# Waking products that read the program's constant of ones in place of a zeroed tile

## The edit

The tile `zeros`, its memset and its semaphore are gone. The waking products read `ones`, a view of the program's constant of 1.0 in bfloat16: one column, spread to 512 columns with a step of zero. Their number, shape and bank stay as they were; their result is still read by nobody.

```diff
-STEPS = ("zeros", "half", "bsum", "gb0", "affsum", "rowsum", "parent", "keep", "diag", "mask0", "root")
+STEPS = ("half", "bsum", "gb0", "affsum", "rowsum", "parent", "keep", "diag", "mask0", "root")
...
-        zeros = sb("zeros", 512, mybir.dt.bfloat16)
+        ones = nc.const_aps.tensor(1.0, [128, 512], mybir.dt.bfloat16)
...
-
-            dve.memset(zeros[:], 0.0).then_inc(done["zeros"], 1)
...
-            pe.wait_ge(done["zeros"], 1)
-            for i in range(N_WARM):
-                mm(bank[N_BANKS - 1][:], zeros[:, 0:128], zeros[:], True, True)
+            for _ in range(N_WARM):
+                mm(bank[N_BANKS - 1][:], ones[:, 0:128], ones, True, True)
```

## What the kernel has to compute

```python
h = relu(einsum('ts,bsh->bth', adj, x @ Wg0 + bg0))
h = relu(einsum('ts,bsh->bth', adj, h @ Wg1 + bg1))
for p in range(1, 5):                       # windows of p positions
    nw = 128 // p
    last = lstm_last(Wih[p-1], Whh[p-1], bih[p-1], bhh[p-1], h[:, :nw*p].reshape(-1, p, 128))
    h[:, arange(nw)*p + p-1] = last
x = layernorm(x + h)

Q, K, V = x @ Wq + bq, x @ Wk + bk, x @ Wv + bv
s = where(adj == 0, -1e9, Q @ K.T * 128**-0.5 + adj * alpha)
refined = softmax(s) @ V @ Wo + bo + x
delta = gamma * (adj @ refined - refined)
x = layernorm(x + refined + delta * is_parent)
```

## The kernel as it stood

| | |
|---|---|
| time, median of 3 runs | 119.53 us (118.97 to 121.83) |
| the profiled execution's own time | 119.03 us |
| span of its slowest core, core 5 | 117.2 us (cores: 116.0 to 117.2) |
| TensorE busy | 109.1 us, 93% of the span |
| VectorE, ScalarE, GpSimd busy | 91.4, 80.6, 23.5 us |
| the eight products of zeros | each 609 to 634 ns, first at 1.2 us, last at 4.2 us |
| memset of the zeros | one, 272 ns, at 0.9 us |
| granted TensorE clock, mean by core | 0.989 to 0.999 |

### One profiled run, no edit

The page is one execution under the profiler, slowest core; times in us unless marked ns, Lnnn a source line. Parts: engine busy times, 40 slices in busy tenths (PEclk is TensorE's granted clock), DMA queues, the critical chain, the costliest instruction groups (busy, mean ns, idle before and its releaser), DMA issues.

```text
span 117.2 us, 2198 instructions; the slowest of 8 cores (116.0 to 117.2 us)
## 1 busy us (share of the span) xinstructions
PE 109.1 (93%) x765; PEld 100.7 (86%) x765; DVE 91.4 (78%) x269; ACT 80.6 (69%) x209; POOL 23.5 (20%) x35
## 2 busy tenths in 40 slices
PE   5959999999989999999999999999999999999940
PEld 2649998897879999998999999979979999999930
DVE  0022655799999799898999979868889999978981
ACT  4004139897898897938576785689387989888850
POOL 1000304045070400002040000000225025403870
PEclk9999999999999999999999999999999999999995
DMA  3897996000000000000000000000000000000064
GB/s 86 203 194 186 360 352 223 17 0 0 0 6 6 0 0 0 0 6 0 0 0 0 0 6 0 0 0 0 0 0 6 0 3 0 3 6 0 0 216 142
DMA packets 3610, 5.92 MB, mean 50 GB/s; under 512 B 528, under 2 KB 2064, under 8 KB 3472
## 3 DMA queue, kind: packets, MB, share of 16 engines
q1 hardware_dynamic: 3456, 5.66, 16.7%
q10 hardware_dynamic: 144, 0.13, 0.5%
HBM read 4.74 MB, written 1.05 MB: 49 GB/s over the span
## 4 chain that ended last, share of the span: by engine, by line
PE 64%; DVE 14%; ACT 9%; DMA 5%; POOL 3%; issue 1%; SPq 1%; DVEq 0%
PE bank L724 62%; DMA weight_xT_sb<-weight_x_t 5%; ACT gate L552 3%; POOL hidden_lo L384 2%; DVE cell L654 2%; DVE y L694 1%; PE bank L796 1%; ACT h1T L533 1%; PE bank L733 1%; POOL rstd L478 1%; DVE final L667 1%; DVE mixing L601 1%; DVE state_hi L667 1%; DVE state_lo L639 1%; ACT gate L538 1%
## 5 line engine op out<-in xcount | busy, mean ns | idle before, releaser
L552 ACT ACTIVATE gate<-bank,gate_bias 128x256 f32<-128x256 f32 (+2 forms) x92 | 41.4, 527 | 10.4 <-PE bank L724 10.3
L724 PE MATMUL bank<-state_hi,wih_hi 128*128 128x256 f32 (+2 forms) x92 | 27.0, 317 | 0.0
L724 PE MATMUL bank<-state_hi,wih_lo 128*128 128x256 f32 (+2 forms) x92 | 26.0, 305 | 0.0
L478 POOL TENSOR_TENSOR rstd<-rstd,neg_half 128x2 f32<-128x2 f32 x16 | 11.1, 703 | 40.9 <-DVE rstd L408 40.9
L724 PEld LDWEIGHTS bank<-state_hi,wih_hi 128*128 128x128 f32 x92 | 17.4, 189 | 1.6 <-DVE state_lo L639 0.3
L724 PEld LDWEIGHTS bank<-state_hi,wih_lo 128*128 128x128 f32 x92 | 17.4, 189 | 0.4
L724 PE MATMUL bank<-state_lo,wih_hi 128*128 128x256 f32 (+2 forms) x92 | 16.5, 310 | 0.0
L538 ACT ACTIVATE gate<-cell 128x256 f32<-128x256 f32 (+2 forms) x26 | 12.1, 475 | 5.3 <-DVE cell L659 3.5
L724 PEld LDWEIGHTS bank<-state_lo,wih_hi 128*128 128x128 f32 x92 | 13.3, 189 | 0.7 <-DVE state_lo L639 0.3
L724 PE MATMUL bank<-hidden_hi,whh_hi 128*128 128x256 f32 (+1 forms) x44 | 12.4, 305 | 0.0
L724 PE MATMUL bank<-hidden_hi,whh_lo 128*128 128x256 f32 (+1 forms) x44 | 11.9, 294 | 0.0
(11 more groups left out here) (94 smaller groups left out, 227.0 us busy)
## 6 DMA issues: line engine op xcount, KB each, us to landing
x<-wih_t SPq DMA_DIRECT2D x4, 256.0 KB, 8.8
x_sb<-x SPq DMA_DIRECT2D x1, 1024.0 KB, 9.9
out<-y SPq DMA_DIRECT2D x8, 128.0 KB, 2.6
weight_xT_sb<-weight_x_t SPq DMA_DIRECT2D x3, 256.0 KB, 7.3
mixed_probT<-whh_t SPq DMA_DIRECT2D x3, 256.0 KB, 7.1
third_sb<-third SPq DMA_DIRECT2D x1, 448.0 KB, 8.1
weight_xT_sb<-weight_x_t SPq DMA_DIRECT2D x1, 192.0 KB, 3.5
first_sb<-first ACTq DMA_DIRECT2D x1, 128.0 KB, 3.7
```

Of the source, the lines that this page charges most:

```text
L478: ins = tt(columns_of, columns_of, neg_half[:, 0:b - a], ALU.pow)
L552: act.activation(gate_tile(n, gate), gate_psum(n, gate), ACT.Tanh, bias=gate_bias[:, w:w + 1], scale=(1.0 if gate == GG else 0.5) * (1.0 i ...
L724: return nc.tensor.matmul(dst, lhsT, rhs, start=start, stop=stop)
```

## On the chip

The edit cost 1.0% of the run time.

| | before | after |
|---|---|---|
| median of six executions | 119.25 us (118.61 to 121.83) | 120.14 us (119.35 to 120.58) |
| ratio of the times, 95% interval | | 1.0102 (1.0065 to 1.0139) |
| mean of all six | 119.87 us | 120.06 us |
| executions of 120 us or more | 2 of 6 | 4 of 6 |
| profiled execution, its slowest core | 119.03 us, 117.2 us | 120.19 us, 118.4 us |

So the ratio says 1.0% slower, and the means of all six say hardly slower at all (1.002).

A forecast was written before the change was run, and what follows sets the result against it. TensorE, busy for 93% of the span, was taken as the bound. Of 0.32 us direct gain, 0 to 0.32 us counted, likeliest some 0.2; 0.3 was taken off 119.53 us: 119.2 us, range 118.6 to 119.9.

The forecast's parts named there:

- No new wait appears, the products start 0.32 us earlier: Kernel start: without the memset and TensorE's wait, the eight waking products begin near 0.87 us instead of 1.19 us.
- A step-zero read keeps the pace: Waking products: reading one column over and over keeps them some 0.42 us apart.
- On core 3 the gain passes down the unbroken run: Core 3, products without a gap: the 0.32 us passes down as far as the first x parts have landed.
- On the slowest core an earlier start only lengthens a wait: 0 gained there: Core 5: TensorE waits for an x part until 7.45 us, so an earlier start gains 0.
- The rise to the faster pace comes earlier too: Core 3's real products: the rise from 0.18 us to 0.13 us each may also come 0.32 us earlier.
- The strongest way to slower was a slow read of one column: Waking products at twice the spacing: 3.4 us more, about 122.3 us; chance of slower by over 2%: 0.05.

The follow-up runs named there:

- second comparison of the changed kernel: The changed kernel run again with no edit, beside the kernel before on one chip; measured ratio 1.000 (0.9905 to 1.0094).

## Review

### Why the prediction was wrong

It said 119.2 us, in a range of 118.6 to 119.9 us, and a small gain; measured were 120.14 us and a ratio of 1.0102 (1.0065 to 1.0139).

**The main cause.** The gain is missing because the x parts bind the start: the first landed at 3.7 to 5.1 us in the profiled execution after, the waking products now end near 4.15 us in place of 4.57 us, and on all eight cores TensorE then waited for an x part, the longest wait of each being 0.30 to 1.89 us; in the profile before, four cores show such a wait. The 0.41 us won at the start end there. The loss comes from single cores whose TensorE works for microseconds at the 1.2 GHz level near the start. On the slowest core of the profile after, the granted clock was 0.57 from 7 to 11 us, and 24 products took 4.41 us where 2.93 us were taken before: 1.48 us lost. Of the other three executions of 120 us or more there is no trace, but in each the slowest core had a mean granted clock of 0.975 to 0.979. The kernel before has such executions too: the slowest core of each of its 18 in the later comparisons had 0.969 to 0.982.

**How much of the 1.0% is the change.** Little that repeats. The ratio of 1.0102 sets six executions of after, four of them of 120 us or more, against four of before without such a one; by the means of all six it is 1.002. Run twice more beside the kernel before, on two chips, the same kernel had ratios of 1.000 (0.9905 to 1.0094) and 1.0006 (0.9976 to 1.0036), and by the means of all executions 0.999 and 1.002. Its executions below 120 us are no faster and no slower than those of before (118.81 against 118.85 us on average on one chip). Executions of 120 us or more were 13 of 24 for it over the three comparisons, and 16 of 40 for the kernel before beside it: 14 points apart, not beyond chance. On the chip with 23 executions of before, its 6 long ones averaged 121.3 us and its other 17 118.8 us, 2.5 us apart; 14 points more of them would make some 0.35 us of the mean, an estimate from these counts. So most of the 0.9 us between the medians is which executions the first comparison met.

**What the earlier end does.** That it makes long executions more frequent is shown best with the number of products held at eight: with zeros in place of ones from the same early start, 5 of 9 executions took 120 us or more, and on that chip 6 of 39 of the kernels that start eight products at the old time (4 of 29 with zeros, 2 of 10 with ones). With nine products from the early start, which end as before, it was 3 of 12, and with eleven none of 6, on a chip where the changed kernel had 4 of 6; so the early start without the early end doesn't bring them back. With five the kernel took 1.0196 times the time of before (1.0155 to 1.0237), all 6 executions over 120 us, but by a clock that rises late and not by one that falls. For the changed kernel itself the effect on the frequency is inferred from these neighbours and not shown. Why one core is caught and its neighbour is not stays open: with nine products, two cores of one execution idled for 2.05 and 2.08 us ahead of their second x part, and the clock of one fell while the other kept its pace.

Point by point:

- *No new wait appears, the products start 0.32 us earlier.* Right in kind, small in size: they start 0.41 us earlier (0.78 against 1.19 us). TensorE's first instruction in its block is at 0.75 us and VectorE's was at 0.86 us, where the prediction let both enter together.
- *A step-zero read keeps the pace.* Right. With the ones read from the old start, the kernel took 1.001 times the time of before (0.9986 to 1.0033), and eight products took 3.60 us as with zeros. The Trainium skill, "TensorE: Matmul & The Clock Gate", section "Seeing it yourself", says that operands of all zeros or all ones alike don't trip the limit that peak current sets on a die. No run here tests that limit by itself; the equal times fit.
- *On core 3 the gain passes down the unbroken run.* Wrong. The run was unbroken before because the waking products lasted until the first x part had landed. With them ended at 4.15 us, core 3 waits for the first x part (lands at 4.61 us) and later for the last (lands at 12.02 us), and its span is 116.5 us, before 116.2 us. The chain of core 3 after:

```profile
3.52 8.50 DMA weight_xT_sb<-weight_x_t
12.02 0.04 issue
12.06 4.75 PE bank L722 x40
```

- *On the slowest core an earlier start only lengthens a wait: 0 gained there.* This is the step that failed. That nothing is gained there was right; that the longer wait costs nothing was assumed without a reason. Core 6 after had finished `XW:0`, the first real product group, by about 5.2 us, idled for 1.89 us, and then lost 1.48 us at the low clock; core 5 before idled for 1.41 us ahead of a still later part and kept its pace. How often a wait costs this is a matter of chance in both kernels, and the first comparison met an execution of 120 us or more four times in six.
- *The rise to the faster pace comes earlier too.* Half right. (The prediction took the paces from durations, 0.18 and 0.13 us; by their starts the products were 0.17 and 0.11 us apart, 2.79 us for sixteen and 0.89 us for eight.) Core 6 had it at the first real product (eight in 1.05 us, 1.51 us on core 5 before), and this speed was spent on reaching the idle wait sooner. On cores 4 and 7, which idled 0.53 and 0.82 us ahead of the first part, it came late: sixteen products in 3.58 us against 2.79 us of core 3 before.
- *The strongest way to slower was a slow read of one column.* It named the wrong rival, and its price counts the gain of 0.3 us twice: 3.1 us more from 119.53 us are 122.6 us and not 122.3 us. The range was drawn for a shift of tenths, while single executions of one kernel lie in two groups 2.5 us apart; one of 121.83 us stood among the three of before. That the median of six fell above the range is mostly the luck of which group they met.

### What to carry to other kernels

Waking products are to be judged by when they end, not only by when they start: best they last until the data has landed, on the latest core. Whoever starts them earlier should add as many as the gap they leave. Here nine and eleven of ones took 1.0017 and 1.0025 times the time of before, both within the noise; eleven had no execution of 120 us or more in six, where before had 8 of 11 on that chip, while ten from the old start had 2 of 11 against 6 of 23, which chance can do. Where time is saved ahead of a load that isn't moved, the saving turns into idle time of TensorE, which can cost more than it gave; and where executions of one kernel fall into two groups, compare how often each occurs beside the medians, chip by chip, and the means of all.

### What the runs showed of the hardware

- The changed kernel on the same inputs gave 118.2 to 122.8 us on one chip; in the five of twelve executions of 120 us or more the slowest core had a mean clock of 0.969 to 0.978. In the profile after, cores 2 and 6 have a granted clock of 0.57 from 7 to 11 us, and core 1 of that chip's profile 0.50 from 8 to 11 us; on cores 4 and 7 after it reads 1.00 while products are 0.22 us apart, and the pace alone tells. The Trainium skill, "TensorE: Matmul & The Clock Gate", section "Seeing it yourself", warns that recorded clock events have been seen to be unreliable and should be checked against the cost of slow products; the trace agrees, as waking products of 512 columns at 0.42 us each stand under 1.00.
- In the second comparison of the changed kernel core 4 had a span of 120.1 us with a mean clock of 0.994, and its products kept the slow pace until about 13 us; a core with 0.978 had 118.4 us. The mean clock shows a fall and misses a late rise, so it does not rank the loss.
- TensorE begins its block 0.11 us before VectorE (0.75 us after, 0.86 us before).
- The first x part landed between 3.7 and 5.1 us and the third between 5.7 and 7.2 us on the cores of one execution, for transfers issued within 10 ns of the same moment on each.
